# ScalarE instead of VectorE normalises x of three of the four groups ahead of the first attention

## The diff under test

Group 0 is normalised by VectorE as before. In groups 1 to 3 VectorE computes one value per token, -mean * rstd (`norm_shift`), and ScalarE computes x * rstd + that value, a tile at a time (`norm` in ScalarE's program). The addition of the encoding (`add_pe`) stays on VectorE, and in the loop it now comes after v of the group before is taken.

```diff
@@
-        stat_step = per_group("stat_step", 3 * G)
+        stat_step = per_group("stat_step", [3 * G] + [2 * G] * (GROUPS - 1))
+        shift_ready, normed = (per_group(name, [0] + [n] * (GROUPS - 1)) for name, n in (("shift_ready", 1), ("normed", G)))
@@ VectorE
+            def norm_shift(g):
+                b = g % 2
+                rstd_ready.wait(dve, g)
+                nc.vector.scalar_tensor_tensor(shift_by[b][:], mv[b][:, :, 0], -1.0, rstd[b][:], ALU.mult,
+                                               ALU.mult).then_inc(shift_ready.sem, 1)
+
             def norm(g):
...
                 stat_step.wait(dve, g)
+
+            def add_pe(g):
+                b = g % 2
+                if g > 0:
+                    normed.wait(dve, g)
@@
-            for g in range(2):
-                moments(g)
-                norm(g)
+            moments(0)
+            norm(0)
+            add_pe(0)
+            moments(1)
+            norm_shift(1)
+            add_pe(1)
@@
                 if g + 2 < GROUPS:
-                    norm(g + 2)
+                    norm_shift(g + 2)
                 take_v(g)
+                if g + 2 < GROUPS:
+                    add_pe(g + 2)
@@ ScalarE
+            def norm(g):
+                b = g % 2
+                shift_ready.wait(act, g)
+                for j in range(G):
+                    nc.scalar.activation(x_in[b][:, j], x_in[b][:, j], ACT.Identity, bias=shift_by[b][:, j:j + 1],
+                                         scale=rstd[b][:, j:j + 1]).then_inc(normed.sem, 1)
@@
             copy_ht(0)
+            norm(1)
             for g in range(GROUPS):
                 for i, kind in kinds_with(g):
                     take_part(g, i, kind, 0)
@@
                 for i, kind in kinds_with(g):
                     take_part(g, i, kind, 1)
+                if g + 2 < GROUPS:
+                    norm(g + 2)
```

## The computation

```python
def _layernorm(x, axis=-1, eps=1e-05):
    m = jnp.mean(x, axis=axis, keepdims=True)
    v = jnp.var(x, axis=axis, keepdims=True)
    return (x - m) / jnp.sqrt(v + eps)
...
    x = L0_attn_x                       # (2, 2048, 256)
    x = x + _layernorm(_L0_attn_ref(_layernorm(x, axis=-1), ...), axis=-1)
    x = x + _layernorm(_L0_ffn_ref(_layernorm(x, axis=-1), ...), axis=-1)
...
# in _L0_attn_ref, 16 heads of 16 columns:
        h = x + _positional_encoding(s, d, x.dtype)[None, :, :]
        q = (h @ Wq + bq).reshape(b, s, H, DH)
        k = (h @ Wk + bk).reshape(b, s, H, DH)
        v = (h @ Wv + bv).reshape(b, s, H, DH)
```

## The kernel as it stood

| what | value |
|---|---|
| time, median of 3 | 692.95 us |
| the profiled execution: span of its slowest core, core 0 | 692.7 us (all cores: 674.4 to 692.7) |
| PE, VectorE (DVE), ScalarE (ACT), GpSimd (POOL) busy | 90%, 73%, 52%, 22% |
| the first 66.0 us: PE, DVE, ACT, POOL busy | 44.8, 51.2, 17.8, 28.1 us |
| granted clock of PE (1 is full), 0 to 66 us, 66 to 78, 78 to 400 | 0.95, 0.63, 0.95 |
| the same, 400 to 460, 460 to 560, 560 to 693 us | 0.74, 0.84, 0.98 |
| first attention matmul | 66.2 us |
| DVE takes products of group 0 / group 1 (ends) | 26.85 / 42.0 us |

### Profiler output for the unedited kernel

One profiled execution on the slowest core, in us unless ns is written; L12 is line 12 of the kernel. 1 busy time (PEld: TensorE's weight loads), 2 busy tenths in 40 slices (PEclk: granted clock), 3 DMA queues, 4 the chain that ended last, 5 costly groups with the idle time before them and its releaser, 6 DMA issues. The chain is left out here.

```text
span 692.7 us, 10314 instructions; the slowest of 8 cores (674.4 to 692.7 us)
## 1 busy us (share of the span) xinstructions
PE 623.0 (90%) x3678; PEld 334.1 (48%) x3678; DVE 508.2 (73%) x1170; ACT 360.0 (52%) x661; POOL 154.5 (22%) x160
## 2 busy tenths in 40 slices
PE   2968999999989999999997595799999999899985
PEld 1545133333333333333333343657666668667674
DVE  4997979899979999999940789555735746846735
ACT  1222046666666666666676043544634746745631
POOL 4642303060303200000000242062035035054011
PEclk9998579999999999999999777688888999999999
DMA  7453226342552411111000400000000000000000
GB/s 203 135 119 106 58 61 98 72 122 64 124 77 51 134 33 31 32 29 27 9 1 23 131 0 0 1 1 1 1 0 1 1 1 1 1 1 0 2 9 30
DMA packets 25970, 31.06 MB, mean 45 GB/s; under 512 B 7588, under 2 KB 22628, under 8 KB 25920
## 3 DMA queue, kind: packets, MB, share of 16 engines
q1 hardware_dynamic: 20608, 19.98, 11.7%
q0 software_dynamic: 3488, 9.32, 6.4%
q10 hardware_dynamic: 1824, 1.12, 0.6%
HBM read 25.42 MB, written 4.92 MB: 44 GB/s over the span
## 5 line engine op out<-in xcount | busy, mean ns | idle before, releaser
L457 DVE TENSOR_REDUCE max_part<-ps_ring 128x1 f32<-128x512 f32 (+1 forms) x384 | 241.4, 681 | 28.8 <-PE ps_ring L626 28.1
L557 ACT ACTIVATE x_in<-ps_s 128x730 f32<-128x730 f32 x128 | 93.0, 777 | 72.4 <-PE ps_s L663 72.2
L557 ACT ACTIVATE pe_in<-ps_s 128x730 f32<-128x730 f32 x128 | 92.9, 778 | 41.7 <-PE ps_s L663 39.8
L626 PE MATMUL ps_ring<-k_stack,q_stack 96*128 96x512 bf16 x192 | 78.9, 429 | 2.1 <-DVE max_part L457 1.1
L626 PE MATMUL ps_ring<-part 96*128 96x512 bf16 x192 | 71.2, 384 | 2.9 <-DMA part<-k_scratch 2.9
L663 PE MATMUL ps_s<-q_stack,k_stack 98*128 98x365 bf16 x256 | 62.0, 326 | 0.3 <-ACT x_in L557 0.3
L663 PE MATMUL ps_s<-part 98*128 98x365 bf16 x256 | 60.1, 320 | 0.2
L1310 PE MATMUL plu<-hn_t,w_sb 128*128 128x128 f32 (+3 forms) x336 | 57.4, 344 | 2.0 <-ACT hn_t L1492 1.2
L1472 ACT ACTIVATE lscores<-lscores,s_bias,s_scale 128x256 f32<-128x256 f32 x80 | 46.8, 587 | 19.7 <-DVE s_bias L1658 19.7
L1310 PEld LDWEIGHTS plu<-hn_t,w_sb 128*128 128x128 f32 (+1 forms) x336 | 47.8, 191 | 11.7 <-issue 3.3
L678 PE MATMUL ps_o<-x_in,v_pad 128*32 128x365 f32 x512 | 53.2, 487 | 0.0
(11 more groups left out here) (194 smaller groups left out, 1059.0 us busy)
## 6 DMA issues: line engine op xcount, KB each, us to landing
k_scratch<-part SPq DMA_DIRECT2D x12, 256.0 KB, 2.8
part<-k_scratch SPq DMA_DIRECT2D x48, 64.0 KB, 2.2
wqkv_sb<-in_L_ffn_wqkv POOLq DMA_DIRECT2D x2, 1536.0 KB, 7.7
w_sb<-in_L_ffn_w POOLq DMA_DIRECT2D x2, 1364.0 KB, 7.2
k_stack<-k_scratch SPq DMA_DIRECT2D x36, 64.0 KB, 2.3
pe_in<-in_const_pe SPq DMA_DIRECT2D x4, 512.0 KB, 9.0
x_in<-in_x SPq DMA_DIRECT2D x3, 512.0 KB, 8.8
w_sb<-in_L_ffn_w POOLq DMA_DIRECT2D x2, 640.0 KB, 5.1
```

The costliest lines, as they stand in the source:

```text
L457: nc.vector.reduce_max(max_part[0:b - a, slot, m:m + 1], use_bank(i)[0:b - a, :], AX_X).then_inc(ring_left, 1)
L557: nc.scalar.activation(probs[step % P_BUFS].rearrange("p (m c) -> p m c", m=2), ps_s[step % S_BUFS][:, :, 0:S_COLS], ACT.Exp).then_inc(exp ...
L626: nc.tensor.matmul(use_bank(i)[0:b - a, :], q_stack[u][0:PAIR_ROWS, a:b], k_stack[u][0:PAIR_ROWS, m * MCOLS:(m + 1) * MCOLS], start=True, ...
```

## Measured

New time over old: 0.9914, so faster.

The changed kernel takes 687.98 us (median of 11 runs, 684.39 to 691.0) against 693.02 us for the kernel before in the same series. The ratio is 0.9914, 95% interval [0.9889, 0.9939]: faster by 0.9%, about 6 us.

The account below looks back on a forecast made before the run. VectorE's normalising, held beside GpSimd, was taken as the long link in the ring before the first attention; 5.7 us from group 1's products and 2 from group 3 bring attention 7 to 8 us earlier: 692.95 - 7 = 686.0 us, range 682 to 690.5.

Parts of the forecast that it names:

- a gain of 7 us ahead of attention: Attention's first matmul, released by the last copy of v at 66.2 us, comes 7 to 8 us earlier; 692.95 - 7 = 686.
- faster by over 1%: Whole kernel's time: chance 0.51 of being faster by over 1%, against 0.46 for within 1% and 0.03 for slower.
- The mechanism: Before the first attention, VectorE's normalising stands still beside GpSimd in groups 1 to 3; moving it to ScalarE takes 17.5 us off VectorE.
- Not all of it on the path: Group 1: matmuls of group 0 run until 23.5 us anyway, so group 1's transposes gain under 1 us.
- How the gain travels: VectorE meets group 1's matmuls on time, its products ending near 36.3 instead of 42.0 us (5.7 gained); group 3 adds 2 us.
- 2 us more: Group 3: normalising falls from 4.98 to about 2.3 us, and the copies of v move into ScalarE's time.
- ScalarE has room: Groups 1 and 2: ScalarE idles 8 us and more before the products, enough for at most 2.3 us of normalising a group.
- the way to a slower kernel: Layers' 100 us (460 to 560 us): granted clock 0.84 falling to 0.78 costs 7.7 us, time about 694; slower had chance 0.03.

## Afterwards

### Why the prediction was right, and where a step was off

I forecast 686.0 us (682 to 690.5) by a gain of 7 us ahead of attention. Measured: 687.98 us, a ratio of 0.9914 [0.9889, 0.9939], a gain of 5 to 6 us. It lies in the range; the chance of "faster by over 1%", put slightly ahead, was the wrong one of the two. The mechanism was as forecast, but three terms of the gain came out smaller or were left out, and the number held in part by luck: the forecast was worked out on core 0, whose first attention matmul came only 4.25 us earlier (66.22 to 61.97 us), not 7 to 8, while the mean of the eight cores gained 5.8 us.

**The main cause.** The kernel is faster because VectorE's normalising stood still beside GpSimd's work, for 5.2, 4.6 and 3.6 us in groups 1 to 3 (6.61, 5.95 and 4.98 us, less the 1.38 us that four tiles take alone), and ScalarE is not held there: it takes 2.07 us. The proof is the kernel before with two pieces of GpSimd's work moved and most of its subtraction left out, VectorE still normalising: its stretches are 1.38 us each, the first attention matmul comes at 56.1 us instead of 67.4, and the kernel takes 0.9879 [0.9832, 0.9926] of the time of before. Neither the work given to ScalarE (1.38 us a group) nor the order was the cost: with the new order alone the first matmul came at 69.1 us and the ratio was 1.001 [0.9976, 1.0045]. The Trainium skill, page "SBUF — State Buffer", section "SBUF: two separate sides", says that VectorE in a mode that takes two ports and GpSimd contend for one pair of ports, which the one that starts first keeps for its whole instruction, and that ScalarE waits for nobody. By that rule, the traces agree, though no row shows in which mode the normalising ran: ScalarE's 2.07 us is the same beside GpSimd's 4.22 us subtraction and in the run without it.

**Not all of it on the path: right.** I said that group 1's 6.61 us is mostly hidden behind TensorE's matmuls of group 0. With ScalarE on group 1 alone the first matmul came at 67.8 us, a ratio of 0.9984 with 1 in its interval; with ScalarE on groups 2 and 3 alone it came at 62.0 us, ratio 0.9934 [0.9894, 0.9973], against 61.6 and 61.1 us in two traces of the full change.

**How the gain travels: the way right, its size too large.** Rows of the kernel before, core 0:

```profile
38.22 1.90 PE L572 MATMUL ps_ring<-ident,h_grp 128*128 128x128 f32 x8 [2.13 <-DVE h_grp L410]
39.28 2.72 DVE L419 TENSOR_SCALAR qk<-ps_s,b_col 128x512 f32<-128x512 f32 x4
...
52.41 1.97 PE L572 MATMUL ps_s<-ident,h_grp 128*128 128x128 f32 x8 [4.37 <-DVE h_grp L410]
```

Before, VectorE came late for the products of group 1 (39.28 us, last one done at 42.0) since it was held in group 2's normalising until 36.9. After, it waits for TensorE and is done at 38.3 us on core 0, 3.7 us earlier. I had said 36.3; the 2 us between are TensorE's, whose matmuls of group 1 began at 28.98 us, as before and not 0.5 us earlier, and took 1.4 us longer (below). From there to the end of group 3's addition I had said 2 us more would be gained; it was 0.8 us. The addition took 1 us longer, as told next, and ScalarE began to normalise group 3 at 43.52 us, 0.9 us after the value that it needs was there, since it first had two casts to finish (2.18 us from 41.44). I had said that ScalarE has room since it idles for 8 us and more before the products of groups 1 and 2; the rows have 8.59 and 7.63 us, but this idle time doesn't lie where the normalising falls. Nothing behind the stage is seen to take the gain back: 5.8 us earlier at the first attention matmul, 0.86% or about 6 us in time.

**The step that was mis-sized: the addition of the encoding.** I left it at 1.23 us. It took 2.23 us in groups 2 and 3, because the new order and ScalarE's turn put it beside GpSimd's subtraction, where before it had followed once GpSimd was done. With GpSimd's subtraction cut to 8 of 512 columns it took 1.22 and 1.23 us. In group 3 TensorE waits for it, so that is 1 us on the path. The Trainium skill, on the same page and in the same section, says that a VectorE instruction with two inputs in SBUF also waits, though only for a GpSimd instruction that reads SBUF. That is what is seen: the same addition took 1.23 us in group 1 beside GpSimd's memset of 3.54 us, which reads nothing, and 2.23 us beside the subtraction, which reads two tensors.

**The term left out: TensorE's clock in this stage.** I put the clock into the layers, as the way to a slower kernel, and took 7.13 us for the 16 matmuls of group 1 as before. They took 8.57 or 8.58 us on cores 0 to 3 and 8.2 to 8.4 us on cores 4 to 7. Windows of core 0, before and after (length of the stretch; PE, weight loads, VectorE, ScalarE and GpSimd busy; granted clock; DMA share; GB/s), then of core 5 after, and two rows of core 0 after:

```profile
24.00:36.00 12.00, 11.60 (x40) 6.75 (x40) 11.93 (x20) 5.16 (x6) 6.86 (x4) 1.00 0.56 151
24.00:36.00 12.00, 12.00 (x39) 7.43 (x38) 10.02 (x19) 6.38 (x10) 8.35 (x4) 0.82 0.47 93
...
28.00:30.00 2.00, 2.00 (x10) 1.63 (x9) 1.98 (x3) 0.96 (x2) 1.73 (x1) 1.00 0.00 0
32.00:34.00 2.00, 2.00 (x5) 0.89 (x4) 0.45 (x1) 1.52 (x4) 2.00 (x2) 0.81 0.45 100
...
24.78 2.28 PE L626 MATMUL ps_ring<-w_sb,h_t 128*128 128x256 f32 x8
48.84 3.24 PE L626 MATMUL ps_ring<-w_sb,h_t 128*128 128x256 f32 x8
```

The granted clock at 24 to 36 us was 0.82 to 0.83 on cores 0 to 3 and 0.91 to 0.92 on cores 4 to 7, and 1.00 on every core before. In stretches of 2 us it is 0.81 on all eight cores, all of 26 to 38 us on cores 0 to 3 and all of 32 to 36 us on cores 4 to 7, and 1.00 soon before and behind; these are shares of the upper level, 2.4 GHz. On core 0 this cost 1.4 us in the 16 matmuls and 0.8 us in those of v ahead of them (2.28 and 2.27 us for 1.89 and 1.89). A second trace of the change, of another series, had 0.81 on all eight cores too. The Trainium skill, page "TensorE: Matmul & The Clock Gate", Part 1, tells of a current limiter that gives 13/16 of the clock (0.81) once three cores of a die run dense matmuls. The 0.81 fits that. But the cause is not settled: the change with a quiet GpSimd, on another chip than that second trace, kept TensorE as busy (12.00 of 12 us) at 1.00, and so did cores 4 and 6 of the kernel before.

The lower level, 1.2 GHz, comes into this stage too. Before, TensorE stood idle for 2.13 and 4.37 us for the additions of groups 2 and 3 and was granted 0.58 and 0.50 right behind them on core 0 (cores 4 and 6 kept 1.00 behind the first of these); after the change it still stood idle for 2.17 us for group 3's addition, was granted 0.50 at 50 to 52 us, and took 3.24 us for the first eight matmuls of v where 1.89 is the time at 1.00. With GpSimd quiet and VectorE normalising, TensorE was not idle there and had 1.00 up to 54 us on all cores, so a part of the 11.3 us gained there is this clock, which comes back once the hold is gone.

The longer addition (1.0 us), ScalarE's late start (0.9) and the clock of 0.81 (2.2) are about 4 us on core 0, where I had expected the first attention matmul at 58 to 59 us and it came at 61.97; they need not all lie on the path.

### What to carry to other kernels

When the same VectorE instruction takes 1.4 us in one group and 5 to 6.6 us in others, look at what GpSimd does in the same microseconds before moving or shortening the instruction: here putting GpSimd's work out of the way (two pieces moved, most of a third left out) gained 11.3 us in the stage, and moving VectorE's to ScalarE 5.8. Moving the victim to ScalarE helps only while the hold is there (with GpSimd quiet the stage took 2.2 us longer with it), and whatever stays on VectorE slides into the same window, so read the instructions behind the moved one too. The longest held stretch need not be the one that pays: group 1 with 6.61 us gave next to nothing, groups 2 and 3 nearly everything, since it was there that TensorE waited long for VectorE (2.13 and 4.37 us on core 0, against 0.74 us in group 1).

### What the runs showed of the hardware that I had not expected

- A 128x1024 fp32 addition of two SBUF tensors on VectorE took 2.23 us beside a GpSimd subtraction and 1.23 us beside a GpSimd memset or alone.
- Four ScalarE activations of 128x256 with scale and bias from SBUF took 2.07 us together, so 0.52 us each in a row, less than the 0.587 us of a single one with its accumulator.
- TensorE's granted clock stood at 0.81 for 6 us and more on all eight cores between 24 and 50 us in three traces: two of the change, one of it with group 1 back on VectorE. The means over 24 to 36 us (0.82 to 1.00) only blur that one value. It stayed at 1.00 there in the kernel before and in four other kernels, run on another chip than two of those three traces; in several of these TensorE was as busy (12.00 of 12 us). What sets it was not found.
- On core 0 of the kernel before, TensorE was granted 0.58 and 0.50 right behind idle stretches of 2.13 and 4.37 us, so the hold on VectorE also lengthened TensorE's own work: eight transposes took 1.97 us in place of 1.09.
